# A two-layer graph network kernel: a group's load queued ahead of stores, features and zeros in layer 0, and split in two in layer 1

**Trace summary.** The page is one execution under the profiler, slowest core; times in us unless marked ns, Lnnn a source line. Parts: engine busy times, 40 slices in busy tenths (PEclk is TensorE's granted clock), DMA queues, the critical chain, the costliest instruction groups (busy, mean ns, idle before and its releaser), DMA issues.

```text
span 3269.7 us, 73183 instructions
## 1 busy us (share of the span) xinstructions
PE 2026.6 (62%) x25733; PEld 1832.8 (56%) x25733; DVE 1518.6 (46%) x2605; ACT 953.3 (29%) x2153; POOL 2096.9 (64%) x2185
## 2 busy tenths in 40 slices
PE   4566556765666556655666556658466566665664
PEld 4466555654666556654666556657445455555553
DVE  7444335433444334433444334435456566565563
ACT  2433223322333223322323223324432222222221
POOL 5766766667666666677666666676246666666564
PEclk9878778787777777887777777878677778777786
DMA  8756766567556665567556765564467887888872
GB/s 249 203 157 175 204 176 170 167 190 195 164 159 170 194 184 169 165 198 191 167 158 170 204 173 169 167 191 120 110 144 174 182 179 176 183 178 178 183 175 58
DMA packets 698666, 565.15 MB, mean 173 GB/s; under 512 B 491228, under 2 KB 605034, under 8 KB 694078
## 3 DMA queue, kind: packets, MB, share of 16 engines
q1 hardware_dynamic: 628600, 453.30, 53.0%
q0 software_dynamic: 69440, 107.94, 12.9%
q10 hardware_dynamic: 416, 0.71, 0.1%
HBM read 294.89 MB, written 266.88 MB: 172 GB/s over the span
## 4 chain that ended last, share of the span: by engine, by line
DMA 39%; PE 34%; DVE 8%; issue 8%; ACT 4%; POOL 3%; SPq 2%; DVEq 1%; ACTq 0%; POOLq 0%
DMA arena<-edge_store 21%; DMA side<-src_store 15%; PE ps_w L1149 12%; PE ps_p L1084 11%; PE ps_r L1137 6%; DVE arena L1544 2%; PE ps_b L1119 2%; POOL edge_store L707 2%; DVE ranking L1470 2%; ACT arena L866 1%; POOL gathered_rows L729 1%; PE ps_p L1076 1%; DMA edge_store<-side,slot_idx 1%; DMA src_store<-arena 1%; DVE arena L1567 1%
## 5 line engine op out<-in xcount | busy, mean ns | idle before, releaser
L729 POOL DMA_INDIRECT gathered_rows<-node_table_l,plain_slot x1116 | 1070.5, 959 | 514.9 <-issue 378.9
L707 POOL DMA_INDIRECT edge_store<-side,slot_idx x1054 | 1018.6, 966 | 572.2 <-issue 539.5
L1084 PE MATMUL ps_p<-w_both,side 80*128 80x128 f32 x3228 | 540.5, 326 | 739.0 <-ACT plain_e L846 634.9
L1084 PEld LDWEIGHTS ps_p<-w_both,side 80*128 80x128 f32 x3228 | 481.6, 232 | 758.8 <-ACT plain_e L846 583.9
L1149 PE MATMUL ps_w<-arena 128*64 128x128 f32 (+1 forms) x9040 | 880.1, 286 | 42.5 <-ACT window L874 26.7
L1149 PEld LDWEIGHTS ps_w<-arena 128*64 128x64 f32 x9040 | 743.2, 152 | 101.9 <-ACT arena L879 36.8
L879 ACT ACTIVATE arena<-arena 128x512 f32<-128x512 f32 (+1 forms) x616 | 366.4, 595 | 1239.2 <-PE ps_w L1149 804.4
L1544 DVE TENSOR_TENSOR arena<-ps_c,dst_rel 128x1024 f32<-128x1024 f32 (+1 forms) x476 | 525.8, 1105 | 188.2 <-PE ps_w L1149 185.5
L1553 DVE TENSOR_TENSOR arena<-ps_r,arena 128x512 f32<-128x512 f32 (+1 forms) x476 | 297.8, 626 | 299.7 <-PE ps_r L1137 265.9
L1567 DVE TENSOR_TENSOR arena<-gathered_rows,plain_e 128x512 f32<-128x512 f32 x70 | 48.1, 687 | 781.5 <-ACT plain_e L846 767.9
L1137 PE MATMUL ps_r<-tab,arena 125*128 125x64 bf16 x5100 | 248.4, 202 | 64.6 <-DVE arena L1529 56.0
(11 more groups left out here) (124 smaller groups left out, 1136.7 us busy)
## 6 DMA issues: line engine op xcount, KB each, us to landing
edge_store<-zeros SPq DMA_DIRECT2D x34, 3300.0 KB, 15.6
arena<-edge_store SPq DMA_DIRECT2D x68, 1650.0 KB, 21.8
src_store<-arena SPq DMA_DIRECT2D x204, 250.0 KB
side<-attr SPq DMA_DIRECT2D x172, 256.0 KB
ranking<-src_store SPq DMA_DIRECT2D x17, 1562.5 KB
side<-src_store SPq DMA_DIRECT2D x17, 1562.5 KB
plain_store<-plain_e SPq DMA_DIRECT2D x35, 512.0 KB
side<-plain_store SPq DMA_DIRECT2D x35, 512.0 KB, 8.2
```

Source lines behind the costliest of these rows:

```text
L707: pool.indirect_dma_start(out=store, in_=stage[:, c, i, :], in_offset=None, out_offset=bass.IndirectOffsetOnAxis(ap=slot_idx[:, s, t + i:t ...
L729: pool.indirect_dma_start(out=rows[s][:, i, :], out_offset=None, in_=table[layer], in_offset=bass.IndirectOffsetOnAxis(ap=plain_slot[:, s, ...
L1084: last = pe.matmul(ps_p[bank][:, i * P:(i + 1) * P], attr_buf[:, slot, e:e + P], w_both[:, :], start=True, stop=True)
```

**Starting point.**

| | before |
|---|---|
| device time, median of 3 runs | 3282.51 us (3263.2 to 3285.31) |
| profiled execution's own time | 3271.53 us |
| its span | 3269.7 us |
| busy: PE / DVE / ACT / POOL | 62% / 46% / 29% / 64% |
| layer 0, 200 to 2200 us | DMA engines 63% busy, 177 to 178 GB/s |
| layer 1, 2600 to 3200 us | DMA engines 82% busy, 178 GB/s |
| ACT waiting for a group's load, layer 0 | 714.4 us in 33 waits |
| PE waiting for the loaded matches, layer 1 | 149.1 us in 17 and 136.5 us in 16 waits |

**Reference program.**

```python
edge_index = jnp.stack([src, dst])
h = jnp.maximum(_layernorm(x), 0.0)
x = x + layer0(h, edge_index, edge_attr_16)   # msg = relu(h[src] + ea @ W_edge.T + b_edge); agg = segment_sum(msg, dst)
                                              # ((h + agg) @ W1.T + b1), batch norm, relu, @ W2.T + b2
h = jnp.maximum(_layernorm(x), 0.0)
x = x + layer1(h, edge_attr_64, edge_index)   # Y = relu([h[src], ea] @ M_W.T + M_b); Z = segment_sum(Y, dst)
                                              # relu([h, Z] @ U_W.T + U_b)
```

**Patch.** In layer 0, SyncE issues `next_edges` (wait for group `m + 2` to have landed, then load it) after the second of the seven match stores, and not after the zeros; the zeros are issued after the fourth store. ScalarE reads the loaded marks (`read_meta`) between the two plain units, and not before both. In layer 1 the load of a group and that of its matches are each cut into columns 0 to 31 and 32 to 49, queued as edges, matches, edges, matches; the first half waits only for unit 3 of the buffer's last user, and TensorE waits for the second half of the matches only at unit 4.

```diff
+LOAD_UNITS = 4
+LOAD_PARTS = ((0, LOAD_UNITS * UNIT), (LOAD_UNITS * UNIT, NODE_COLS - LOAD_UNITS * UNIT))
...
+            def load_edges_part(g, p, k):
+                j, nj = LOAD_PARTS[k]
+                sp.dma_start(edge[p][:, j:j + nj, :], store_groups[bass.ds(g, 1), 0:CAP * NODE_COLS, D:D + HALF_ROW]
+                             .rearrange("a (p j) c -> p (a j) c", j=NODE_COLS)[:, j:j + nj, :]).then_inc(dense_sems[1].e_landed[p], 16)
...
-            def load_src(g, p):
-                sp.dma_start(src_l1[p], src_store[bass.ds(g, 1)].rearrange("a p e -> (a p) e")).then_inc(src_landed[p], 16)
+            def load_src_part(g, p, k):
+                j, nj = LOAD_PARTS[k]
+                sp.dma_start(src_l1[p][:, j * P:(j + nj) * P], src_store[bass.ds(g, 1), :, j * P:(j + nj) * P]
+                             .rearrange("a p e -> (a p) e")).then_inc(src_landed[p][k], 16)
...
                 for u in range(NU):
                     store_src(m + 1, 1 - s, u)
+                    if u == 1 and not (isinstance(m, int) and m + 2 >= NB):
+                        next_edges(m, s)
                     if more and u in (2, 4, 5, 6):
                         load(m, (2, 4, 5, 6).index(u) + 2)
-                if more and more_fill:
-                    sp.wait_ge(filled[s], n * 16 + 32)
-                    sp.sem_inc(sp_released, 1)
-                    fill(m + (AHEAD + 1), s)
-                if not (isinstance(m, int) and m + 2 >= NB):
-                    next_edges(m, s)
+                    if u == 3 and more and more_fill:
+                        sp.wait_ge(filled[s], n * 16 + 32)
+                        sp.sem_inc(sp_released, 1)
+                        fill(m + (AHEAD + 1), s)
...
             def next_group(m, s):
 
-                sp.wait_ge(dense_sems[1].rows_used, units(m, NU - 1) + 2)
-                sp.sem_inc(sp_released, 1)
-                load_edges(1, m + 2, s)
-                load_src(m + 2, s)
+                for k, u in enumerate((LOAD_UNITS - 1, NU - 1)):
+                    sp.wait_ge(dense_sems[1].rows_used, units(m, u) + 2)
+                    sp.sem_inc(sp_released, 1)
+                    load_edges_part(m + 2, s, k)
+                    load_src_part(m + 2, s, k)
...
-                act.wait_ge(d.e_landed[p], gn * 16 + 16)
+                act.wait_ge(d.e_landed[p], (gn * 16 + 16) * (1 + layer))
...
-                if not last:
-                    read_meta(layer, m + 2, n + 1, s)
                 for v, (t, nt) in enumerate(PLAIN_UNITS):
+                    if v == 1 and not last:
+                        read_meta(layer, m + 2, n + 1, s)
                     if layer == 0:
...
-                    if layer == 1 and i == 0:
-                        pe.wait_ge(src_landed[p], (n + s) * 16 + 16)
+                    if layer == 1 and i % (2 * LOAD_UNITS) == 0:
+                        pe.wait_ge(src_landed[p][u // LOAD_UNITS], (n + s) * 16 + 16)
```

More of the change, by code:

```diff
@@ L400, in build @@
         src_stored = [sem(f"src_stored{s}") for s in range(2)]
-        src_landed = [sem(f"src_landed{s}") for s in range(2)]
+        src_landed = [[sem(f"src_landed{s}_{k}") for k in range(2)] for s in range(2)]
         rows_landed = [[sem(f"rows_landed{s}_{v}") for v in range(NV)] for s in range(2)]
@@ L518, in fill, with load_edges @@
                              zeros[:, :].unsqueeze(1).broadcast_to([P, NODE_COLS * ROW // ZEROS, ZEROS]))                    .then_inc(filled[s], 16)
[L520 to L523, removed]
+            def load_edges(g, p):
+                sp.dma_start(edge[p], store_groups[bass.ds(g, 1), 0:CAP * NODE_COLS, 0:HALF_ROW]
+                             .rearrange("a (p j) c -> p (a j) c", j=NODE_COLS)).then_inc(dense_sems[0].e_landed[p], 16)
+            def load_edges_part(g, p, k):
+                j, nj = LOAD_PARTS[k]
+                sp.dma_start(edge[p][:, j:j + nj, :], store_groups[bass.ds(g, 1), 0:CAP * NODE_COLS, D:D + HALF_ROW]
+                             .rearrange("a (p j) c -> p (a j) c", j=NODE_COLS)[:, j:j + nj, :]).then_inc(dense_sems[1].e_landed[p], 16)
             def group_landed(g):
@@ L605, in _ @@
             group_landed(0)
-            load_edges(0, 0, 0)
+            load_edges(0, 0)
             keep_acc(0)
@@ L611, in _ @@
             group_landed(1)
-            load_edges(0, 1, 1)
+            load_edges(1, 1)
             for u in range(NU):
@@ L620, in next_edges @@
                 sp.sem_inc(sp_released, 1)
-                load_edges(0, m + 2, s)
+                load_edges(m + 2, s)
             def turn(n, s, more=True, more_fill=True):
@@ L653, in _ @@
             for g in range(2):
-                load_edges(1, g, g)
+                for k in range(2):
+                    load_edges_part(g, g, k)
             sp.wait_ge(slots_ready, NB + 1)
@@ L657, in _ @@
                 sp.wait_ge(src_stored[slot], NB // 2 * NU * 16)
-            load_src(0, 0)
+            for k in range(2):
+                load_src_part(0, 0, k)
             sp.wait_ge(dense_sems[0].plain_used, plain_units(PARTS - 1, NV - 1))
@@ L668, in _ @@
             sp.wait_ge(table_stored[1], 16 * NG)
-            load_src(1, 1)
+            for k in range(2):
+                load_src_part(1, 1, k)
             def next_group(m, s):
-                sp.wait_ge(dense_sems[1].rows_used, units(m, NU - 1) + 2)
-                sp.sem_inc(sp_released, 1)
-                load_edges(1, m + 2, s)
-                load_src(m + 2, s)
+                for k, u in enumerate((LOAD_UNITS - 1, NU - 1)):
[3 more added lines that the diff above has]
+                    load_src_part(m + 2, s, k)
             def next_plain(m, s):
@@ L1169, in first_group @@
                     u = i // 2
-                    if layer == 1 and i == 0:
-                        pe.wait_ge(src_landed[0], 16)
+                    if layer == 1 and i % (2 * LOAD_UNITS) == 0:
+                        pe.wait_ge(src_landed[0][u // LOAD_UNITS], 16)
                     gather(layer, 0, 0, i)
```

**Predicted.** Layer 0 was taken as bound by the late group load, then by GpSimd's issue; layer 1 by gapless transfers. From 3282 us, minus 174 and 25 us in layer 0 and 0 in layer 1, about 3083 us, range 3035 to 3170 us.

**Outcome.** The kernel now needs 5.5% less time.

The changed kernel takes 3093.59 us (median of 4 runs, 3091.59 to 3100.86); the kernel before took 3277.52 us in the same comparison. The ratio is 0.9448, with a 95% interval of 0.9409 to 0.9486. The profiled execution spans 3099.0 us against 3269.7 us before.

A forecast was written before the change was run, and what follows sets the result against it.

The forecast's parts named there:

- The wait that was named: Layer 0: 21 to 22 us per turn for the group's load behind the zeros; issuing it earlier hides nearly all.
- One premise: Layer 0: the data the group's load fetches landed long before, so only the load's place in the queue delays it.
- the limit the prediction gave: Layer 0: GpSimd's 31 scatters and 16 gathers back to back end a turn at 59.1 us at best; 60 us taken.
- the sum: Whole kernel: 3282 us less 174 and 25 us in layer 0, 0 in layer 1, about 3083 us.
- its way to a slower kernel: Layer 0: match stores stall behind load and zeros, SyncE's wait blocks features; about 3340 us; slower given 0.06.
- the turns with scatters: Layer 0: 31 turns, each 5.6 us shorter with GpSimd's issue as the limit, gain 174 us.
- the turns after the last scatter: Layer 0: the few turns without scatters, free of GpSimd's limit, may gain 25 us by the same hidden wait.
- the failing step: Layer 1: split loads move the same bytes through the same few engines; counted 0, with up to 40 us of gain.

**Why the prediction was right, and where its terms were not.**

**The wait that was named was the one that went.** The prediction said that in layer 0 the engines stood 21 to 22 us per turn behind the group's load, queued after the zeros, and that an earlier place in the queue would hide it. ScalarE's wait for the marks fell from 714.4 us to 6.2 us. With the load moved alone, zeros and marks left where they were, the kernel took 3053.23 us in one run, as fast as all of layer 0's part (3056.12 us). The early load is the main cause of the gain, and the other two edits in layer 0 add nothing that shows. One premise held only for the old place: that the group's rows had landed long before the load. At the new place SyncE, with the load moved alone, waited 297.0 us in 96 waits for them (300 to 1700 us, some 12.6 us per turn). That cost nothing that shows, since the marks still waited only 5.6 us in all.

**The turn shrank by a third of that wait, because GpSimd had only 7 us to give.** It issues 47 indirect transfers per turn at 1.26 us (0.96 us and 0.30 us between), and 59.1 us of them was the limit the prediction gave. Measured: 59.6 us per turn in the changed kernel, with no idle time of GpSimd at the turn's boundary. That GpSimd's issue is the limit once the load is early is seen from its row, with no idle time above 0.3 us from 300 to 1700 us when the load alone is moved, and was shown by taking scatters away: with the load moved alone and 23 scatters instead of 31, the kernel fell from 3053.23 us to 2833.02 us, and its mean turn from 59.5 to 52.2 us. It stopped 3 us above the 49 us that GpSimd then needs, so other work sets the turn by then.

**In the whole change GpSimd is not the only limit, which the sum did not count on.** With 23 scatters the whole change kept a turn of 58.4 us (3062.17 us in all). A second loop runs through SyncE's queue: the zeros go out after the fourth store, the next match store takes 5.6 to 8.5 us to issue behind them, the features behind that land 10 to 11 us later, and projection and scatters wait for them. The prediction had these stalls only as its way to a slower kernel; they exist, and in that run they ended 1.2 us short of the limit that was there anyway.

**The terms of the sum.** For the turns with scatters the prediction took 31 x 5.6 = 174 us from one turn of 65.6 us; the mean turn before was 66.6 us, and the last scatter of layer 0 was issued at 2006.7 us instead of 2217.9 us, so this term was 211 us. For the turns after the last scatter it took 25 us; from that scatter to the last plain unit the time went from 94.3 to 91.0 us, 3 us. So these turns hardly gained by the hidden wait. Together 199 us were forecast for layer 0, and 214.5 us were measured.

**Layer 1 was the failing step: forecast 0, measured +48 us.** It held that the same bytes through the same few engines take the same time, since the transfers fill the turn without a gap. The same bytes took longer in two parts: with layer 1's loads left whole the kernel took 3056.12 us, 37 us less than the changed kernel, and layer 1 took 806.1 us instead of 850.0 us. In the four runs with whole loads, the kernel before among them, layer 1 took 802 to 806 us; in the two with both loads cut, 849 and 850 us. With only the matches cut, rows of 12,800 bytes becoming 8,192 and 4,608, layer 1 took 863.3 us in one run, so that cut carries the loss. The number of engines is not what sets the turn either: with the matches loaded in two transfers of whole rows that more engines share, the turn stayed at 24.2 us. That run also shows that a second transfer by itself need not cost anything.

What went with the loss is SyncE's time for issuing the match loads: 11.7 us per turn whole, 12.3 us cut by rows, 20.5 us with only the matches cut by columns, and 22.4 us in the changed kernel, where SyncE waited for nothing any more and its issuing is the chain that ended last. Why the issuing takes so long, and whether it or the transfers behind it set the turn, was not tried; nor was whether the shorter rows matter, or the order in which they meet the edges' rows. Nor do the transfers alone explain the turn of the kernel before. Its chain has two match loads, each from issue to landing,

```profile
2585.15 29.67 DMA side<-src_store
...
2633.24 30.06 DMA side<-src_store
```

with 18.4 us of work, about half of it TensorE's, between them: 48.1 us for two turns.

That the total came within 11 us of the forecast is partly luck. In layer 0 a term 37 us too small and one 22 us too large made up a surplus of 15 us, which offset part of layer 1's loss of 48 us, and the sum started from 3282 us where the comparison gave 3277.52 us.

**What to carry to other kernels.**

When a wait is moved out of the way, look for the engine with the least idle time in the turn, and not at the length of the wait: here 21.6 us of waiting were worth 7 us, the idle time of GpSimd's row. Taking some of that engine's work away is the test: if the turn does not follow, as in the whole change, a second limit lies just below. Of several edits made together, run them apart: one edit had all the gain, two had none that shows, and cutting transfers that already ran without gaps cost 37 us. Look also at the engine that issues the transfers: in layer 1 its issuing time rose from 11.7 to 22.4 us of a turn of 25.6 us.

**What the runs showed of the hardware.**

- A larger share of the engines in the match stretch (0.5 to 0.7 instead of 0.4 to 0.5) moved its bytes hardly faster: 148 GB/s on average instead of 141, all traffic counted.
- Cutting 125 rows of 12,800 bytes by columns into 8,192 and 4,608 bytes lengthened the turn of layer 1 from 24.3 to 25.9 us; cutting the same load by rows did not (24.2 us). The cut by columns raised the time for which the match loads held SyncE from 11.7 to 20.5 us per turn, the cut by rows to 12.3 us.
- A match store right behind the 3.3 MB of zeros held SyncE for 5.6 to 8.5 us (changed kernel, 300 to 1700 us); the median match store of the kernel before took 0.28 us to issue.
- GpSimd's pitch of 1.26 us per indirect transfer did not change with the load of the DMA engines: the gap stayed at 0.30 us while their mean share in layer 0 rose from 0.63 to 0.73.
